# Cross-attention on one core: the context of the later pairs is split first and turned by DMA

## The edit

For pairs 4 to 7 ScalarE and VectorE read the context from SBUF as it was loaded, scale it and write the high and low f16 parts to `ctx_part`; SyncE then issues one transposing DMA for each pair, from SBUF to SBUF (`ctxD`), 128 x 1024 f16. TensorE takes its operands of these pairs from `ctxD` (for G, the moving operand is two runs of 120 columns) and no longer turns them. The parts are made in steps 3, 5, 7 and 9. VectorE's stands ahead of the rescale, ScalarE's ahead of the third copy of x. Pairs 0 to 3 are turned as before, with a place each in `ctxT`. `ctx_part` is cleared once at the start.

```diff
--- before.py
+++ after.py
@@ -51,8 +51,13 @@
     SCALE = float(E) ** -0.5
     PAIRS = B // 2
     IN_GROUP = B // GROUPS
+    BY_PE = 4
     assert T == RJ * P and E == EC * P and L == LC * P and M <= P and EC * M <= 512
     assert LC == 2 and FC == 4 and EC == 4 and RJ == 4 and B == 16 and IN_GROUP == 4
+
+    def split_step(pair):
+
+        return 2 * pair - 5
 
     def pool_units(b):
 
@@ -129,7 +134,9 @@
         back_y = sb("back_y", [P, GROUPS])
         ctx_nat = sb("ctx_nat", [M, B, L + 1])
         abs_ctx = sb("abs_ctx", [M, 2, IN_GROUP, L], F16)
-        ctxT = sb("ctxT", [P, 3, 2, LC, 2 * M], F16)
+        ctxT = sb("ctxT", [P, BY_PE, 2, LC, 2 * M], F16)
+        ctx_part = sb("ctx_part", [P, 2, 2, 2, L], F16)
+        ctxD = sb("ctxD", [P, PAIRS - BY_PE, 2, 2, LC, P], F16)
         xbuf = sb("xbuf", [P, XRING, RJ, E])
         obuf = sb("obuf", [P, ORING, RJ, E])
         xT = sb("xT", [P, EC, T])
@@ -230,6 +237,8 @@
         ctx_turned = sem("ctx_turned")
         ctx_high = sem("ctx_high")
         ctx_low = sem("ctx_low")
+        ctx_zeroed = sem("ctx_zeroed")
+        ctxD_in = [sem(f"ctxD_in{p}") for p in range(PAIRS - BY_PE)]
         v_done = sem("v_done")
         v_copied = sem("v_copied")
         v_high = sem("v_high")
@@ -305,6 +314,12 @@
 
             for b in range(-2, B - 2):
 
+                for pair in range(BY_PE, PAIRS):
+                    if split_step(pair) == b + 2:
+                        sp.wait_ge(ctx_low, pair + 1)
+                        sp.dma_start_transpose(ctxD[:, pair - BY_PE].rearrange("p i h c m -> p (i h c) m"),
+                                               ctx_part[:, pair % 2].rearrange("m i h l -> m (i h l)"))\
+                            .then_inc(ctxD_in[pair - BY_PE], 16)
                 if b >= 0:
                     store(b)
                 if b + XRING + 2 < B:
@@ -355,7 +370,12 @@
 
             def context_g(pair, half, ps):
 
-                pe.wait_ge(ctx_low, pair + 1)
+                if pair < BY_PE:
+                    pe.wait_ge(ctx_low, pair + 1)
+                else:
+                    pe.wait_ge(ctxD_in[pair - BY_PE], 16)
+                    if half == 0:
+                        pe.wait_ge(g_copied, EC * pair)
                 if half == 1 and pair > 0:
                     pe.wait_ge(g_copied, EC * pair + 2 if pair > 1 else EC)
                 steps = [(c, *parts) for c in range(LC) for parts in PASSES]
@@ -365,8 +385,13 @@
                         pe.wait_ge(qk_high, e + 1)
                         pe.wait_ge(qk_low, e + 1)
                     for n, (c, of_w, of_ctx) in enumerate(steps):
-                        mm = pe.matmul(ps[:, i * 2 * M:(i + 1) * 2 * M], qk_part[:, of_w, c, e * P:(e + 1) * P],
-                                       ctxT[:, pair % 3, of_ctx, c, :], start=(n == 0), stop=(n == len(steps) - 1))
+                        if pair < BY_PE:
+                            moving, at = ctxT[:, pair, of_ctx, c, :], ps[:, i * 2 * M:(i + 1) * 2 * M]
+                        else:
+                            moving = ctxD[:, pair - BY_PE, :, of_ctx, c, 0:M]
+                            at = ps[:, i * 2 * M:(i + 1) * 2 * M].rearrange("p (i m) -> p i m", m=M)
+                        mm = pe.matmul(at, qk_part[:, of_w, c, e * P:(e + 1) * P], moving,
+                                       start=(n == 0), stop=(n == len(steps) - 1))
                 mm.then_inc(g_done, 1)
 
             def context_v(b):
@@ -375,8 +400,13 @@
                     pe.wait_ge(v_low, b)
                 steps = [(c, *parts) for c in range(LC) for parts in PASSES]
                 at = b % 2 * M
+                pair = b // 2
                 for n, (c, of_ctx, of_w) in enumerate(steps):
-                    mm = pe.matmul(v_ps[0:M, :], ctxT[:, b // 2 % 3, of_ctx, c, at:at + M], wv_part[:, of_w, c, :],
+                    if pair < BY_PE:
+                        turned = ctxT[:, pair, of_ctx, c, at:at + M]
+                    else:
+                        turned = ctxD[:, pair - BY_PE, b % 2, of_ctx, c, 0:M]
+                    mm = pe.matmul(v_ps[0:M, :], turned, wv_part[:, of_w, c, :],
                                    start=(n == 0), stop=(n == len(steps) - 1))
                 mm.then_inc(v_done, 1)
 
@@ -479,8 +509,8 @@
                 scores(s, 0, 2)
                 product(s - 1, 0)
                 product(s - 1, 1)
-                if s % 2 == 1 and (s + 3) // 2 < PAIRS:
-                    pe.wait_ge(ctx_in_sem[(s + 3) // IN_GROUP], 16)
+                if s in (1, 3):
+                    pe.wait_ge(ctx_in_sem[1], 16)
                     turn_ctx((s + 3) // 2)
                 product(s - 1, 2)
                 product(s - 1, 3)
@@ -525,8 +555,17 @@
             def ctx_to_high(pair):
                 act.wait_ge(ctx_turned, pair + 1)
                 at = ctx_column(2 * pair // IN_GROUP)
-                act.activation(ctxT[:, pair % 3, HIGH].rearrange("p c m -> p (c m)"), cg_ps[:, 0:4 * M], ACT.Copy,
+                act.activation(ctxT[:, pair, HIGH].rearrange("p c m -> p (c m)"), cg_ps[:, 0:4 * M], ACT.Copy,
                                scale=scale[:, at:at + 1]).then_inc(ctx_high, 1)
+
+            def ctx_rows_to_high(pair):
+                act.wait_ge(ctx_in_sem[2 * pair // IN_GROUP], 16)
+                act.wait_ge(ctx_zeroed, 1)
+                if pair >= BY_PE + 2:
+                    act.wait_ge(ctxD_in[pair - BY_PE - 2], 16)
+                at = ctx_column(2 * pair // IN_GROUP)
+                act.activation(ctx_part[0:M, pair % 2, :, HIGH, :], ctx_nat[:, 2 * pair:2 * pair + 2, 0:L], ACT.Copy,
+                               scale=scale[0:M, at:at + 1]).then_inc(ctx_high, 1)
 
             def copy_g(pair, half, ps):
                 group = 2 * pair // IN_GROUP
@@ -632,6 +671,9 @@
                 exponential(s - 1)
                 if s == 1:
                     bound_ctx(2)
+                for pair in range(BY_PE, PAIRS):
+                    if split_step(pair) == s:
+                        ctx_rows_to_high(pair)
                 copy_xT(s, 2)
                 probs_to_high(s - 1)
                 copy_xT(s, 3)
@@ -716,8 +758,15 @@
             def ctx_to_low(pair):
                 at = ctx_column(2 * pair // IN_GROUP)
                 dve.wait_ge(ctx_high, pair + 1)
-                dve.scalar_tensor_tensor(ctxT[:, pair % 3, LOW].rearrange("p c m -> p (c m)"), cg_ps[:, 0:4 * M],
-                                         scale[:, at:at + 1], ctxT[:, pair % 3, HIGH].rearrange("p c m -> p (c m)"),
+                dve.scalar_tensor_tensor(ctxT[:, pair, LOW].rearrange("p c m -> p (c m)"), cg_ps[:, 0:4 * M],
+                                         scale[:, at:at + 1], ctxT[:, pair, HIGH].rearrange("p c m -> p (c m)"),
+                                         ALU.mult, ALU.subtract).then_inc(ctx_low, 1)
+
+            def ctx_rows_to_low(pair):
+                at = ctx_column(2 * pair // IN_GROUP)
+                dve.wait_ge(ctx_high, pair + 1)
+                dve.scalar_tensor_tensor(ctx_part[0:M, pair % 2, :, LOW, :], ctx_nat[:, 2 * pair:2 * pair + 2, 0:L],
+                                         scale[0:M, at:at + 1], ctx_part[0:M, pair % 2, :, HIGH, :],
                                          ALU.mult, ALU.subtract).then_inc(ctx_low, 1)
 
             def key_sum(g):
@@ -818,6 +867,7 @@
                                                 rstd[:, b % 2, j:j + 1], beta_all[:], ALU.mult, ALU.add)
                 done.then_inc(dve_out if b < B - 2 else last_out[b - B + 2][j], 1)
 
+            dve.memset(ctx_part[:], 0.0).then_inc(ctx_zeroed, 1)
             dve.memset(eps_all[:], EPS).then_inc(zeros_set, 1)
             dve.memset(minus_half[:], -0.5).then_inc(zeros_set, 1)
             dve.memset(own_bound[:], 0.0).then_inc(zeros_set, 1)
@@ -924,6 +974,9 @@
                 if s == IN_GROUP:
                     dve.wait_ge(back_v_done, 4)
                 copy_v(s)
+                for pair in range(BY_PE, PAIRS):
+                    if split_step(pair) == s:
+                        ctx_rows_to_low(pair)
                 if s < IN_GROUP:
                     key_dot(s)
                 rescale(norm, RJ - 1)
@@ -932,8 +985,8 @@
                 v_to_low(s)
                 residual(y, 0)
                 residual(y, 1)
-                if s % 2 == 1 and (s + 3) // 2 < PAIRS:
-                    ctx_to_low((s + 3) // 2)
+                if s == 3:
+                    ctx_to_low(3)
                 residual(y, 2)
                 residual(y, 3)
             softmax_bias(B - 1)
```

## The computation

```python
q = einsum('bte,ef->btf', emb, Wq) + bq         # emb = x: 16 x 512 x 512, f32
k = einsum('bml,le->bme', latent, Wk) + bk      # latent = ctx: 16 x 120 x 256
v = einsum('bml,le->bme', latent, Wv) + bv
w = softmax(einsum('bte,bme->btm', q, k) * E ** -0.5, axis=1)   # over t
x = einsum('btm,bme->bte', w, v) + emb
mu, var = mean(x, -1), var(x, -1)
out = (x - mu) * rsqrt(var + 1e-6) * gamma + beta
```

## The kernel as it stood

| | before |
|---|---|
| median of 3 runs | 203.65 us (203.02 to 204.78) |
| the profiled execution, time | 203.85 us |
| its span | 201.8 us |
| TensorE busy | 192.4 us (95%) |
| VectorE busy | 168.3 us (83%) |
| ScalarE busy | 164.3 us (81%) |
| GpSimd busy | 143.4 us (71%) |
| DMA, mean | 194 GB/s |
| chain that ended last: TensorE, GpSimd | 75%, 10% |

### Profiler output for the unedited kernel

One profiled execution on the slowest core, in us unless ns is written; L12 is line 12 of the kernel. 1 busy time (PEld: TensorE's weight loads), 2 busy tenths in 40 slices (PEclk: granted clock), 3 DMA queues, 4 the chain that ended last, 5 costly groups with the idle time before them and its releaser, 6 DMA issues.

```text
span 201.8 us, 3389 instructions
## 1 busy us (share of the span) xinstructions
PE 192.4 (95%) x1041; PEld 123.2 (61%) x1041; DVE 168.3 (83%) x398; ACT 164.3 (81%) x337; POOL 143.4 (71%) x163
## 2 busy tenths in 40 slices
PE   6999999999999999999999999999999999999970
PEld 5899584665657474847574757475756555644330
DVE  0489788899999989797979897978889888989890
ACT  2645787788979997998799979987999988988760
POOL 1010000068796999999999797979798988999990
PEclk9999999999999999999999999999999999999995
DMA  6999994320555093908392727191726450505177
GB/s 183 299 396 293 239 332 162 106 104 0 208 203 216 0 331 138 357 11 265 153 351 120 300 115 296 73 352 63 300 119 234 183 208 3 208 2 209 42 298 284
DMA packets 9134, 39.14 MB, mean 194 GB/s; under 512 B 797, under 2 KB 2717, under 8 KB 5277
## 3 DMA queue, kind: packets, MB, share of 16 engines
q1 hardware_dynamic: 8828, 38.41, 53.2%
q10 hardware_dynamic: 288, 0.52, 0.7%
HBM read 22.15 MB, written 16.78 MB: 193 GB/s over the span
## 4 chain that ended last, share of the span: by engine, by line
PE 75%; POOL 10%; ACT 5%; DVE 3%; DMA 2%; issue 1%; DVEq 1%; POOLq 0%
PE s_ps L419 23%; PE xT_ps L389 11%; PE v_ps L379 8%; PE xT_ps L408 8%; PE cg_ps L368 7%; PE a_ps L408 4%; PE b_ps L408 4%; POOL obuf L997 4%; POOL obuf L992 4%; DMA wk_nat<-in_L_xattn_Wk 2%; PE cg_ps L352 2%; POOL rstd L1020 2%; ACT abs_ctx L593 1%; ACT xT L543 1%; PE a_ps L341 1%
## 5 line engine op out<-in xcount | busy, mean ns | idle before, releaser
L419 PE MATMUL s_ps<-xT,gT 128*120 128x512 f32 x128 | 60.0, 592 | 0.0
L992 POOL TENSOR_TENSOR obuf<-obuf,gamma_all 128x512 f32<-128x512 f32 x44 | 55.3, 1285 | 1.2 <-ACT obuf L578 1.1
L997 POOL TENSOR_TENSOR obuf<-obuf,beta_all 128x1024 f32<-128x1024 f32 (+1 forms) x29 | 53.0, 1844 | 0.1
L543 ACT ACTIVATE xT<-xT_ps 128x512 f32<-128x512 f32 x64 | 36.1, 592 | 5.1 <-PE xT_ps L389 5.0
L419 PEld LDWEIGHTS s_ps<-xT,gT 128*120 128x120 f32 x128 | 23.1, 183 | 19.9 <-issue 16.0
L578 ACT ACTIVATE obuf<-obuf,shift,rstd 128x512 f32<-128x512 f32 x44 | 33.8, 808 | 1.5 <-POOL shift L1024 1.4
L389 PEld LDWEIGHTS xT_ps<-ident,xbuf 128*128 128x128 f32 x256 | 29.4, 141 | 8.4 <-issue 8.0
L389 PE MATMUL xT_ps<-ident,xbuf 128*128 128x128 f32 x256 | 33.2, 273 | 0.0
L572 ACT ACTIVATE square_junk<-obuf,y_sum 128x512 f32<-128x512 f32 x44 | 31.2, 711 | 1.1 <-DVE obuf L779 0.6
L379 PE MATMUL v_ps<-wv_part,ctxT 128*120 128x512 f16 x96 | 23.3, 379 | 0.0
L408 PE MATMUL xT_ps<-v_part,prob_part 120*128 120x512 f16 x90 | 22.8, 379 | 0.0
(11 more groups left out here) (168 smaller groups left out, 312.7 us busy)
## 6 DMA issues: line engine op xcount, KB each, us to landing
xbuf<-in_x SPq DMA_DIRECT2D x16, 1024.0 KB, 5.9
out<-obuf SPq DMA_DIRECT2D x14, 1024.0 KB, 3.9
ctx_nat<-in_ctx SPq DMA_DIRECT2D x4, 480.0 KB, 16.2
wq_nat<-in_L_xattn_Wq SPq DMA_DIRECT2D x2, 512.0 KB, 5.5
out<-obuf SPq DMA_DIRECT2D x4, 256.0 KB, 2.5
wk_nat<-in_L_xattn_Wk SPq DMA_DIRECT2D x1, 512.0 KB, 4.0
wv<-in_L_xattn_Wv SPq DMA_DIRECT2D x1, 512.0 KB, 10.7
out<-obuf ACTq DMA_DIRECT2D x2, 256.0 KB, 4.0
```

Of the source, the lines that this page charges most:

```text
L419: mm = pe.matmul(scores_bank(b), gT[:, b // 2 % 2, e, b % 2 * M:(b % 2 + 1) * M], xT[:, e, :], start=(e == 0), stop=(e == EC - 1))
L543: act.activation(xT[:, e, :].rearrange("p (j q) -> p j q", q=P), xT_ps[e % 2][:], ACT.Copy)\
L992: pool.tensor_tensor(obuf[:, b % ORING, j, :], obuf[:, b % ORING, j, :], gamma_all[:], ALU.mult)\
L997: pool.tensor_tensor(obuf[:, b % ORING, first:end, :], obuf[:, b % ORING, first:end, :], beta_all[:].unsqueeze(1).broadcast_to([P, end - f ...
```

## On the chip

New time over old: 1.0231, so slower.

| | before | after |
|---|---|---|
| median, 6 runs each | 203.88 us (203.02 to 206.63) | 208.40 us (207.57 to 208.66) |
| ratio to before | | 1.0231, 95% interval 1.0208 to 1.0254 |
| span of the profiled execution | 201.8 us | 205.5 us |

The kernel became 2.3% slower; the range had ended at 204.2 us. The profiled run after is the fastest of its six, 207.57 us against 203.85 us before, so the traces account for 3.7 us and not for the whole 4.5 us between the medians.

A forecast was written before the change was run, and what follows sets the result against it. From 79 to 104 us the chain of waits was taken as all TensorE's, with no gap. Four removed groups of turns at 0.41 us each take 1.6 us off, giving 202.0 us, range 201.0 to 204.2.

The forecast's parts named there:

- The turns cost 0.41 us a group, 1.6 us in all: TensorE's chain of waits: each of the four removed groups of four context turns adds 0.41 us; removing them saves 1.6 us.
- The products from the DMA's output cost the same: TensorE's G products: the moving operand keeps 240 columns, so they should cost the same as before.
- ScalarE's part is covered by 1.29 us of slack: ScalarE's part, ahead of the third copy of x, delays the probabilities about 0.7 us; 1.29 us before the first product covers it.
- Little is added to TensorE's path, both parts move earlier: ScalarE's and VectorE's copies of the context, 0.66 and 0.72 us, move earlier and add little to TensorE's path.
- And stay about as long: The same two copies, 0.66 us on ScalarE and 0.72 us on VectorE, keep about their length after the move.
- The way to slower is a late DMA that holds the stores, 207 us: Transposing DMA, 10 us or more, delays a store and so TensorE, 1 to 1.5 us in four steps; over 1% slower: 0.15.

## Afterwards

### Why the prediction was wrong

Main cause: in step 3 VectorE's low part of pair 4, whose inputs (the loaded context and ScalarE's high part of pair 4) were ready at 51.92 us, left VectorE idle for 2.78 us, until 57.21 us, waiting for ScalarE's high part of pair 3, the last that TensorE still turns. Both kinds of pair share a count; the low part of pair 4 waits for 5, and ScalarE reaches 5 only with pair 3. Behind it waited the rescale (which empties the bank that the fourth product writes next), and behind that TensorE's fourth product, 3.29 us. The granted clock then averaged 0.61 for 4.1 us, and the work behind the stall took 1.73 us more. With semaphores of its own for the new parts, and nothing else changed, the kernel took 203.76 us in place of 208.40 us.

Point by point:

- "The turns cost 0.41 us a group, 1.6 us in all": right. Steps 7, 9 and 11 went from 10.71 to 10.30 us. With the low part's operand read from PSUM, and so all stalls gone, step 5 did too, and the steps from 1 to 13 took 137.76 in place of 139.24 us.
- "The products from the DMA's output cost the same": right; steps with them are 10.3 us.
- "ScalarE's part is covered by 1.29 us of slack": right in effect; in no run did TensorE wait for the probabilities in steps 3 to 13.
- "Little is added to TensorE's path, both parts move earlier": this step failed. The slack was worked out for ScalarE's part and the probabilities alone. VectorE's part stands ahead of the rescale, which the fourth product waits for, and in order: whatever it waits for, TensorE waits for. In the kernel before, the rescale of step 3 ended at 56.75 us and the fourth product began at 57.48 us, 0.73 us of slack, just the length of one such instruction and nothing for a wait (rows below, the first block). Which event brings the count to 5 can be read from the diff, by writing down both engines' order in step 3: rows of pair 4, then turned pair 3, the reverse of the numbers. With semaphores of its own for the new parts that wait was gone and step 3 took 11.72 us in place of 15.72.
- "And stay about as long": this failed as well. The high part did (0.73 us against 0.66), the low part did not. With the context's rows and the high part both in SBUF it took 0.74 us where GpSimd was idle or at small work, and up to 2.58 us beside GpSimd's multiplications and additions over obuf; with one operand read from PSUM instead (an instruction of the same size, on values that are not the context's) it took 0.74 us in all four steps, two of them in the middle of GpSimd's additions. Even with the count mended this holds TensorE 1.87 us, so that the kernel comes to 203.76 us against 203.66 before, in place of the 202.0 us forecast; with the operand in PSUM the time was 202.13 us, against 203.32 us for the kernel before on that chip. That is a gain of 1.2 us where 1.6 us were forecast. The kernel before already had a witness: its dot for the key, two operands in SBUF and 257 elements, took 0.42 us in its fastest and 1.66 us in its slowest case (the slow one stands in the same block).
- "The way to slower is a late DMA that holds the stores, 207 us": close in number, wrong in cause. The transposing DMAs landed in 6.0 us (median, 9.6 us at most), where TensorE first read their output 21.8 us after the first issue (26 us in the forecast), and no engine waited for one or for a store.

The kernel before, in step 3:

```profile
...
53.44 3.77 POOL L997 TENSOR_TENSOR obuf<-obuf,beta_all 128x1024 f32<-128x1024 f32 x2
...
54.41 1.66 DVE L731 SCALAR_TENSOR_TENSOR key_junk<-ctx_nat,w_row 120x257 f32<-120x257 f32 x1
...
56.01 0.74 DVE L817 SCALAR_TENSOR_TENSOR obuf<-b_ps,rstd,beta_all 128x512 f32<-128x512 f32 x1
...
57.48 0.81 PE L408 MATMUL b_ps<-v_part,prob_part 120*128 120x512 f16 x3
...
```

The kernel after, in step 5, with its longest low part:

```profile
...
79.73 4.04 POOL L1050 TENSOR_TENSOR obuf<-obuf,beta_all 128x1024 f32<-128x1024 f32 x2
...
80.06 2.58 DVE L768 SCALAR_TENSOR_TENSOR ctx_part<-ctx_nat,scale,ctx_part 120x512 f16<-120x512 f32 x1
...
```

This low part began 0.33 us into a GpSimd addition whose like took 2.33 us alone, and ended at 82.64 us: that is 2.00 us left of the addition and 0.58 us more. The other three that began inside such an addition, in this kernel and in the one with counts of its own, came out alike: they took 1.48 to 1.73 us and ended 0.57 to 0.59 us behind its end. GpSimd's two additions took 4.04 us there against 3.57 us undisturbed, as the second had to wait in turn. The Trainium skill, SBUF — State Buffer, section "Who interferes with whom", states that a VectorE instruction with two SBUF inputs contends with a GpSimd instruction that reads SBUF, that the lock on what they share is an exclusive one, and that the order of issue decides which of the two blocks. By that rule, the trace agrees.

### What to carry to other kernels

When a diff puts new work of another order on an existing semaphore, write down for each wait which event brings the count there; a count names an amount, not the item, and in-order engines pass the wait on to everything behind it. It can also let an instruction go too early: in the kernel after, the low part of pair 4 (done at 58.28 us) brings the count to the 4 that TensorE's G of pair 3 waits for, while pair 3's own low part ended at 62.98 us. What keeps G of pair 3 in its place is the third residual, which stands behind that part on VectorE and which TensorE's second turn of x waits for. Slack has to be worked out for every instruction that moves, against what stands behind it on its engine. And an elementwise operation that moves from a PSUM to an SBUF operand isn't the same operation when GpSimd is busy: take its cost from rows with both operands in SBUF, at their slowest.

### What the runs showed of the hardware that was not expected

- A VectorE operation over 120 x 512 elements with both operands in SBUF took 0.74 to 2.58 us beside GpSimd's instructions, and 0.742 to 0.744 us with one in PSUM; GpSimd loses too, 4.04 against 3.57 us for a pair of additions.
- A stall of 3.29 us cost 5.02 us: of the 1.73 us on top about 1.56 us are the lower clock behind it (an estimate), as stalls of 0.63, 0.84 and 1.29 us, with the granted clock at 1.00, cost 0.17 to 0.19 us beyond their length.
- A transposing DMA of 128 x 1024 f16 from SBUF to SBUF landed in 5.8 to 9.6 us behind a 1 MB load on the same queue, and its issue held SyncE 1.9 to 3.7 us in the kernel after (1.2 us at least in the others), against 0.33 us for a plain one.
- GpSimd's first reduction over the partitions began 0.3 us after its input in four builds and 2.3 us after it in two, with its own code unchanged; it is worth about 1.6 us of the whole and was not explained.
